# Second attention: values of two key tiles in a row, maxima over two banks at once, scores and exponentials in halves

## The edit

From the second quad on, maximum chunks go in pairs: two matmul groups into banks 0-1 or 4-5, and one reduction over both. Banks 4-5 are taken from the scores, which now always use banks 2-3, one bank per half (two heads); each half has its own semaphore count, its own exponential of 512 columns, and waits for the same half of the step before. The values of steps 2k and 2k+1 are weighed together in step 2k+2; the last tile of a quad is weighed alone in the first step of the next, so a quad has six double places and one single one. `step_work` and `chunk_room` count the weighing in the steps where it now is, and place the chunks in twos.

```diff
--- before.py
+++ after.py
@@ -57,6 +57,7 @@
 SROWS = len(STACK_Q) * DH
 VW = DH + 1
 CH = [(0, 401), (401, 400), (801, 400), (1201, 400)]
+MAX_PAIRS = [((0, 400), 401), ((801, 1201), 400)]
 MAGIC = float(1.5 * 2 ** 23)
 LN_EPS = 1e-5
 
@@ -127,17 +128,27 @@
     for quad in range(1, QUADS):
         first = (quad - 1) * KT - 2
         window = range(max(0, first), first + KT)
-        work = [chunk_room(beside.get((i // KT, i % KT), [])) for i in window]
+        work = [chunk_room(beside.get((i // KT, i % KT), []), i) for i in window]
         done, placed = 0, 0
         for i, w in zip(window, work):
             done += w
-            until = round(NMAX * done / sum(work))
-            for n in range(placed, until):
+            until = 2 * round(NMAX * done / sum(work) / 2)
+            for n in range(placed, until, 2):
                 put(i, "max", quad, n)
             placed = until
     return beside
 
 
+def max_count(quad, n):
+
+    return n + 1 if quad == 0 else NMAX + (quad - 1) * NMAX // 2 + n // 2 + 1
+
+
+def max_bank(quad, n):
+
+    return 0 if max_count(quad, n) % 2 == 1 else 4
+
+
 def kind(job):
 
     return job[-1] if job[0] in ("tail", "query") else job[0]
@@ -148,22 +159,28 @@
     return 7 if b + 1 < B else {"turn_x": 5, "up": 0, "gate": 1, "down": 2, "expert": 3}.get(part, 7)
 
 
-def step_work(jobs):
+def weighed(i):
+
+    kt = i % KT
+    return (i - 1,) if kt == 0 and i >= KT else (i - 2, i - 1) if kt % 2 == 0 and kt else ()
+
+
+def step_work(jobs, i):
 
     cost = {"k": 8 * 401, "v": 16 * D, "out": 2 * 4 * P, "shift": 8 * P, "up": 16 * D, "down": 16 * D,
             "expert": 16 * D, "turn_x": 4 * 4 * P, "turn_o": 4 * P, "project": 4 * D, "gate": 4 * 4 * E,
             "turn_xq": 4 * P, "project_q": 4 * D, "turn_q": 4 * 4 * P}
-    return 4 * LQ + 4 * LQ + sum(cost.get(kind(j), 0) for j in jobs)
-
-
-def chunk_room(jobs):
+    return 4 * LQ + 4 * LQ * len(weighed(i)) + sum(cost.get(kind(j), 0) for j in jobs)
+
+
+def chunk_room(jobs, i):
 
     busy = {"out": 2 * 2 * D, "bias": 2 * 2 * D, "scale": 3 * 2 * D, "round": 4 * 2 * D, "project": 2 * 2 * D,
             "residual": 2 * 2 * D, "moments": 2 * 2 * D, "variance": 2 * D, "norm": 2 * 2 * D, "up": 2 * 2 * D,
             "gate": 2 * 2 * D, "down": 3 * 2 * D, "expert": 2 * 2 * D, "join": 4 * 2 * D, "q_moments": 3 * 2 * D,
             "q_variance": 2 * D, "q_norm": 3 * 2 * D, "q_scale": 6 * 2 * D, "q_round": 3 * 2 * D,
             "project_q": 6 * 2 * D}
-    return max(0, step_work(jobs) + 1969 - 0.6 * sum(busy.get(kind(j), 0) for j in jobs))
+    return max(0, step_work(jobs, i) + 1969 - 0.6 * sum(busy.get(kind(j), 0) for j in jobs))
 
 
 def beside_experts():
@@ -649,7 +666,7 @@
             heads = slice(4 * (quad % 2), 4 * (quad % 2) + 4)
             eng.wait_ge(*key_parts_out(max(s, 1)))
             if quad >= 4:
-                eng.wait_ge(sc_mm, KT * (quad - 3))
+                eng.wait_ge(sc_mm, 2 * KT * (quad - 3))
             for g, j in enumerate(STACK_K):
                 eng.dma_start(kst[g * DH:(g + 1) * DH, s % 2, heads],
                               kscr[s % 2, j].rearrange("(h d) k -> d h k", d=DH)[:, heads])\
@@ -1292,17 +1309,22 @@
 
                 b, s, u, c = quad // 4, quad // 2, n // len(CH), n % len(CH)
                 h = 4 * (quad % 4) + u // 2
-                ca = 8 * len(CH) * quad + n
                 if n == 0:
                     pe.wait_ge(*stacked(quad))
                     pe.wait_ge(q_stk[b], 96)
-                if ca >= 2:
-                    pe.wait_ge(mx_rdy, ca - 1)
-                a, m = CH[c]
                 q0 = b * LQ + (u % 2) * P
-                for r in range(0, P, width):
-                    last = mm(bank(ca % 2)[r:r + width, 0:m], qst[0:SROWS, h, q0 + r:q0 + r + width],
-                              kst[0:SROWS, s % 2, h % HALF, a:a + m], start=True, stop=True)
+                if quad == 0:
+                    if n >= 2:
+                        pe.wait_ge(mx_rdy, n - 1)
+                    spans = [(bank(n % 2), *CH[c])]
+                else:
+                    pe.wait_ge(mx_rdy, max(NMAX, max_count(quad, n) - 2))
+                    starts, m = MAX_PAIRS[c // 2]
+                    spans = [(bank(max_bank(quad, n) + k), a, m) for k, a in enumerate(starts)]
+                for bnk, a, m in spans:
+                    for r in range(0, P, width):
+                        last = mm(bnk[r:r + width, 0:m], qst[0:SROWS, h, q0 + r:q0 + r + width],
+                                  kst[0:SROWS, s % 2, h % HALF, a:a + m], start=True, stop=True)
                 last.then_inc(mx_mm, 1)
 
             def keep_busy(n):
@@ -1374,25 +1396,24 @@
                         pe.wait_ge(ld_ffn, 80)
                     if i == 1:
                         pe.wait_ge(v_ev, 2 * NV)
-                    if i >= 2:
-                        pe.wait_ge(ex_rdy, i - 1)
+                if i >= 1:
+                    pe.wait_ge(ex_rdy, 2 * i - 1 + first // 2)
                 for k in (first, first + 1):
                     h = 4 * (quad % 4) + k
                     width = QUARTER if quad in QUARTERED else P
                     for r in range(0, n, width):
                         z = min(r + width, n)
-                        last = mm(bank(2 + 2 * (i % 2), 2)[r:z, k * LQ:(k + 1) * LQ],
+                        last = mm(bank(2 + first // 2)[r:z, (k - first) * LQ:(k - first + 1) * LQ],
                                   kst[0:SROWS + 3, s % 2, h % HALF, kt * P + r:kt * P + z],
                                   qst[0:SROWS + 3, h, b * LQ:(b + 1) * LQ], start=True, stop=True)
-                if first == 2:
-                    last.then_inc(sc_mm, 1)
+                last.then_inc(sc_mm, 1)
 
             def weigh(i):
 
                 quad, kt = i // KT, i % KT
                 b = quad // 4
                 n = P if kt < KT - 1 else KLAST
-                pe.wait_ge(ex_rdy, i + 1)
+                pe.wait_ge(ex_rdy, 2 * i + 2)
                 if kt == 0:
                     pe.wait_ge(v_ev, NV * (b + 1))
                     if quad >= 1:
@@ -1521,7 +1542,7 @@
                     maxima = [j for j in jobs if j[0] == "max"]
                     others = [j for j in jobs if j[0] != "max"]
 
-                    total, count = step_work(others), len(maxima)
+                    total, count = step_work(others, KT * quad + kt), len(maxima)
                     passed = [0]
 
                     width = QUARTER if quad in QUARTERED else P
@@ -1537,11 +1558,10 @@
                         pace(2 * LQ)
                         scores(quad, kt, 2)
                         pace(2 * LQ)
-                        if quad or kt:
-                            weigh(KT * quad + kt - 1)
-                        pace(4 * LQ)
-                    elif quad == QUADS and kt == 0:
-                        weigh(STEPS - 1)
+                    for i in weighed(KT * quad + kt):
+                        if i < STEPS:
+                            weigh(i)
+                    pace(4 * LQ * len(weighed(KT * quad + kt)))
                     beside(others, pace)
                     while maxima:
                         max_scores(*maxima.pop(0)[1:], width)
@@ -1790,11 +1810,12 @@
                     if quad < QUADS:
                         i = KT * quad + kt
                         n = P if kt < KT - 1 else KLAST
-                        act.wait_ge(sc_mm, i + 1)
-                        if i >= 3:
-                            act.wait_ge(av_mm, i - 2)
-                        fn(pr[i % 3][0:n, :], bank(2 + 2 * (i % 2), 2)[0:n, :], ACT.Exp, scale=SCALE1)\
-                            .then_inc(ex_rdy, 1)
+                        for half in range(2):
+                            act.wait_ge(sc_mm, 2 * i + half + 1)
+                            if i >= 3 and half == 0:
+                                act.wait_ge(av_mm, i - 2)
+                            fn(pr[i % 3][0:n, 512 * half:512 * half + 512], bank(2 + half)[0:n, :], ACT.Exp,
+                               scale=SCALE1).then_inc(ex_rdy, 1)
                     if kt == 0 and 1 <= quad <= QUADS:
                         out_copy(quad - 1)
                     beside(quad, kt)
@@ -2120,12 +2141,16 @@
                     v.tensor_tensor(qpart[:, 2, :], qTf[:, :], qpart[:, 1, :], ALU.subtract).then_inc(qpart_rdy, 1)
 
             def max_chunk(quad, n):
-                m = CH[n % len(CH)][1]
-                ca = 8 * len(CH) * quad + n
-                dve.wait_ge(mx_mm, ca + 1)
-                v.tensor_reduce(mxc[quad % 2][:, n:n + 1], bank(ca % 2)[:, 0:m], AX_X, ALU.max).then_inc(mx_rdy, 1)
-                if n == 8 * len(CH) - 1:
-                    dve.wait_ge(mx_rdy, ca + 1)
+                c, ca = n % len(CH), max_count(quad, n)
+                dve.wait_ge(mx_mm, ca)
+                if quad == 0:
+                    made, into = bank(n % 2)[:, 0:CH[c][1]], mxc[0][:, n:n + 1]
+                else:
```

(5 more changed lines are left out.)

## The computation

```python
def _L1_xattn_ref(x, cond, wq, bq, wkv, bkv, wp, bp):
    q = _qdq(x) @ _qdq(wq).T + bq
    kv = cond @ wkv.T + bkv
    k, v = jnp.split(kv, 2, axis=-1)
    ...
    scale = 1.0 / np.sqrt(Dh)
    attn = jax.nn.softmax(jnp.einsum('bnhd,bmhd->bhnm', q, k) * scale, axis=-1)
    o = jnp.einsum('bhnm,bmhd->bnhd', attn, v).reshape(B, N, C)
    out = _qdq(o) @ _qdq(wp).T + bp
    return out
```

## The kernel as it stood

| | |
|---|---|
| time, median of 3 runs | 771.01 us (769.99 to 773.38) |
| the profiled execution's own time | 765.42 us |
| its span | 763.6 us |
| TensorE matmuls busy | 706.3 us, 92% |
| TensorE weight loads busy | 418.7 us, 55% |
| VectorE busy | 544.1 us, 71% |
| ScalarE busy | 385.8 us, 51% |
| GpSimd busy | 217.3 us, 28% |
| chain that ended last | PE 56%, DVE 21%, issue 13%, POOL 4%, DMA 3%, ACT 3% |
| maxima reduced (L2126) | 512 of 572 ns, 284.2 us |
| exponentials (L1796) | 208 of 1024 ns, 212.0 us |

### One profiled run, no edit

How to read it: one execution, slowest core, us unless ns; L and a number is a source line. 1 busy time by engine, 2 the same in 40 slices (tenths; PEclk the granted TensorE clock), 3 DMA queues, 4 the chain that set the end, 5 groups by cost and what they waited for, 6 DMA issues and landing times.

```text
span 763.6 us, 14426 instructions
## 1 busy us (share of the span) xinstructions
PE 706.3 (92%) x5643; PEld 418.7 (55%) x5643; DVE 544.1 (71%) x1200; ACT 385.8 (51%) x532; POOL 217.3 (28%) x212
## 2 busy tenths in 40 slices
PE   7999999989989899988998999989999999899986
PEld 4445767764878774435444545544545554355544
DVE  4977998553563428779888787777877777887814
ACT  2100443444644452566666664667674566564770
POOL 2398313131473126306007032005114003100000
PEclk9999999999999999999999999999999999999999
DMA  9900000203377869924744955702693800650000
GB/s 294 372 0 1 1 1 1 87 0 128 130 252 251 170 152 154 119 56 63 147 51 151 129 64 118 92 1 87 134 121 98 114 1 1 132 64 15 3 3 14
DMA packets 40366, 72.05 MB, mean 94 GB/s; under 512 B 6308, under 2 KB 27684, under 8 KB 39397
## 3 DMA queue, kind: packets, MB, share of 16 engines
q1 hardware_dynamic: 37416, 60.39, 37.1%
q0 software_dynamic: 2736, 9.07, 4.9%
q10 hardware_dynamic: 144, 1.64, 0.7%
HBM read 48.66 MB, written 22.42 MB: 93 GB/s over the span
## 4 chain that ended last, share of the span: by engine, by line
PE 56%; DVE 21%; issue 13%; POOL 4%; DMA 3%; ACT 3%; SPq 0%; POOLq 0%; DVEq 0%; ACTq 0%
PE ps L1304 11%; PE ps L1404 10%; PE ps L1384 7%; PE ps L1118 5%; DVE small L2126 5%; PE ps L1108 5%; PE ps L1218 2%; POOL r L790 2%; PE ps L1032 2%; PE ps L1075 2%; PE ps L1063 2%; DVE small L1936 1%; DVE r L1904 1%; DVE r L1911 1%; DVE r L1834 1%
## 5 line engine op out<-in xcount | busy, mean ns | idle before, releaser
L2126 DVE TENSOR_REDUCE small<-ps 128x1 f32<-128x400 f32 (+1 forms) x512 | 284.2, 572 | 81.2 <-PE ps L1304 74.8
L1796 ACT ACTIVATE r<-ps 128x1024 f32<-128x1024 f32 (+1 forms) x208 | 212.0, 1024 | 89.5 <-PE ps L1384 87.6
L1304 PE MATMUL ps<-r 96*128 96x400 bf16 (+3 forms) x689 | 171.5, 338 | 16.9 <-DVE small L2126 13.2
L1404 PE MATMUL ps<-r 128*17 128x256 f32 (+1 forms) x1664 | 130.0, 384 | 2.8 <-ACT r L1796 2.4
L1384 PE MATMUL ps<-r 99*128 99x256 bf16 (+3 forms) x1288 | 125.6, 272 | 0.4 <-ACT r L1774 0.4
L1304 PEld LDWEIGHTS ps<-r 96*128 96x128 bf16 (+1 forms) x689 | 49.8, 96 | 128.0 <-DVE small L2126 91.7
L1384 PEld LDWEIGHTS ps<-r 99*128 99x128 bf16 (+3 forms) x1288 | 83.5, 98 | 28.8 <-issue 4.2
L871 POOL TENSOR_TENSOR r<-r 128x401 bf16<-128x401 f32 (+3 forms) x72 | 66.4, 955 | 91.7 <-ACT r L1633 90.8
L1118 PE MATMUL ps<-wkvT,r 128*128 128x256 f32 (+1 forms) x208 | 55.1, 382 | 1.1 <-ACT r L1644 0.8
L1404 PEld LDWEIGHTS ps<-r 128*17 128x17 f32 (+1 forms) x1664 | 29.8, 95 | 47.0 <-issue 35.2
L1108 PE MATMUL ps<-r,wkvT 128*128 128x400 f32 (+1 forms) x128 | 52.2, 504 | 1.1 <-DVE x L1942 0.7
(11 more groups left out here) (260 smaller groups left out, 957.0 us busy)
## 6 DMA issues: line engine op xcount, KB each, us to landing
r<-kscr SPq DMA_DIRECT2D x90, 200.1 KB, 8.6
kscr<-r SPq DMA_DIRECT2D x18, 400.2 KB, 3.7
r<-in_ctx_dram SPq DMA_DIRECT2D x3, 1601.0 KB, 6.7
r<-xscr SPq DMA_DIRECT2D x14, 256.0 KB, 4.1
yscr<-r SPq DMA_DIRECT2D x14, 256.0 KB, 4.2
xscr<-hT SPq DMA_DIRECT2D x1, 2432.0 KB, 21.8
kscr<-r POOLq DMA_DIRECT2D x6, 400.2 KB, 4.4
r<-qscr SPq DMA_DIRECT2D x18, 128.0 KB, 5.1
```

The source lines that it names most:

```text
L1304: last = mm(bank(ca % 2)[r:r + width, 0:m], qst[0:SROWS, h, q0 + r:q0 + r + width], kst[0:SROWS, s % 2, h % HALF, a:a + m], start=True, st ...
L1404: last = mm(bank(6)[32 * k:32 * k + VW, 0:LQ], vx[0:n, b % 2, kt, h, :], pr[i % 3][0:n, k * LQ:(k + 1) * LQ], start=kt == 0, stop=kt == KT ...
L1796: fn(pr[i % 3][0:n, :], bank(2 + 2 * (i % 2), 2)[0:n, :], ACT.Exp, scale=SCALE1)\
L2126: v.tensor_reduce(mxc[quad % 2][:, n:n + 1], bank(ca % 2)[:, 0:m], AX_X, ALU.max).then_inc(mx_rdy, 1)
```

## Forecast, written ahead of the run

TensorE was taken to set the pace in the second attention. Losses of 20 us (bare pairs), 8 (copies) and 4 (last quad), less 10 (filled pairs) and 5 (quad ends), summed to +17 us: 788 us, range 764 to 808.

## Measured

Slower: a run takes 1.9% more time than it did.

The changed kernel takes 783.36 us (median of 10 runs, 780.68 to 789.27), the kernel before 768.47 us in the same sessions (764.74 to 773.38): a ratio of 1.0188, with a 95% interval of 1.0157 to 1.0219. It is some 15 us slower. The ratios leave out executions in which the chip was in its slower state, the medians take in all.

A forecast was written before the change was run, and what follows sets the result against it.

The forecast's parts named there:

- a saved change of form: Second attention, TensorE: entering and leaving the weighing's narrow form costs about 0.2 us; one saved in 96 step pairs, 20 us.
- The stall in a bare pair: Odd steps without weighing: TensorE waits about 0.7 us for exponentials, taking a bare pair from 2.9 to about 3.35 us.
- The net loss: Pairs of steps with no side work beside them: each loses 0.45 us, 20 us over 45 pairs.
- How many bare pairs: Second attention: 45 pairs of steps have no projections or transposes to hide the stall, losing 20 us in all.
- the last quad: End of the second attention, where no maxima are made: 4 us lost.
- A reduction over two banks: VectorE's maxima: one reduction over two banks takes 1.0 us, less than 2 x 0.572.
- 35 was reckoned: VectorE's reductions of maxima: about 35 us of its time saved, mostly off the path.
- the 5 us which this was to give back: Quad ends, where TensorE waits for VectorE's reductions: perhaps 5 us of the saved VectorE time returns.
- The 50 filled pairs: Pairs with projections or transposes beside the odd step: stall hidden, each gains 0.2 us, 10 us in all.
- the 8 us for copies that delay an exponential: Key and value copies that delay the exponential: 8 us lost.

## Review

### Why the prediction was right, and which terms of its sum were off

**The cause.** The forecast was a slower kernel, +17 us: the scores of each half have only one bank left, so in steps that weigh no values TensorE would wait for the exponential to empty it. The kernel became 15 us slower (783.4 against 768.5 us), and that wait is the main cause. With three quarters of each exponential's columns left out and all else as it was, the changed kernel fell to 757.9 us, 25.5 us less; the same cut in the kernel before took 4.7 us. So the wait costs about 21 us. These medians come from two sessions; by the ratios to the kernel before in each session it is about 27 us. Without the wait the change would be a small gain: with the exponentials cut short in both, the changed kernel took 757.9 us and the kernel before 765.9, which is 8 us or 1% more.

**It takes both halves of the change.** With each tile's values weighed alone again, but the scores still on one bank for each half, the exponentials split and the maxima over two banks, the kernel took 767.4 us against 769.8 of the kernel before. A bare step (one with only its two maximum chunks, its scores and its weighing) took 1.45 us in both. The weighing (0.56 us) was what TensorE did while ScalarE emptied the bank. Moved out of every second step, it no longer fills that time, and when it comes, doubled, ScalarE has nothing to do for 1.06 us. In a version with weighing in twos and a reduction for each chunk, giving the scores their second pair of banks back was worth some 18 us (819.1 to 800.7 us).

**What weighing in twos saves.** The weighing uses a narrow form of the array (17 columns in each of four groups), and the prediction put a saved change of form at 0.2 us. Without the wait a bare pair of steps takes 2.66 us against 2 x 1.45 = 2.90, so 0.24 us; two weighings in a row take 0.99 us where two apart take 2 x 0.56. The Trainium skill, in "TensorEngine Tiling (Array Packing)", section Key Properties, says that changing the tiling mode drains TensorE. The trace agrees in direction: a chunk after a weighing took 0.28 us, a chunk after scores 0.17. Over 96 pairs 0.24 us would be 23 us, an estimate; but with short exponentials in both kernels the whole change gained only 8 us. Where the rest went is not shown, beyond 2.5 us of waits at the quads' ends (20.6 against 18.1 us in those two runs).

**The stall in a bare pair** was put at 0.7 us and the pair at 3.35 us (its own terms, 2.9 - 0.2 + 0.7, give 3.4). It measured 3.23 - 2.66 = 0.57 us and 3.23 us. The term was mis-sized: the prediction took 2 x 0.598 us for the two half exponentials of a step, and four in a row take 2.17 us, so 1.08 us for two, since the second begins before the first has ended. The net loss is thus 0.33 us a bare pair where 0.45 was reckoned. The Trainium skill, in "ScalarE: Activation LUTs", section Rules for kernel authors, budgets about 0.3 us and 0.83 ns an element for an activation whose bias is a pointer operand; by that 512 columns are 0.73 us, an estimate. The exponentials here read no bias in the profile, and took 0.595 us.

**How many bare pairs.** The prediction counted 45. In the chain of the changed kernel from 306 to 760 us the stall of a bare pair, with its 0.24, 0.25 and 0.60 us about the exponential, stands 30 times, 5 of them in the last quad, where no maxima are made. So the count too was too high, as far as the chain shows it; 30 x 0.57 = 17 us, an estimate, is near the 21 us above. In the last quad a pair took 2.68 us against 2.18 before, some 3 us over six pairs, where 4 was reckoned.

**VectorE.** A reduction over two banks was estimated at 1.0 us; it took 0.99. The group fell by 33.9 us (284.2 to 250.3) where 35 was reckoned. The step that failed is the 5 us which this was to give back where TensorE waits at the quads' ends. The last reduction of a quad is followed on VectorE by a short chain that makes the row shift of the next quad from the maxima, and TensorE's waits moved from the reductions (the first line, before) to that chain (the second, after; total, times, longest):

```profile
PE ps L1304 <- DVE small L2126: 13.0, 18, 2.3
PE ps L1385 <- DVE nst L2162: 15.4, 11, 2.7
```

With the smaller parts, 4.3 us for the row shift before, and 2.5 us for the reductions and 3.0 us behind VectorE's output work after, that is 17.3 us before and 20.9 us after, no gain. With each tile weighed alone and the reductions still over two banks, these waits were 10.7 us. So the reductions over two banks did give some of it back, and weighing in twos, with the placement of the chunks that goes with it, took it away; how it does so is not shown.

**The clock.** A part of the 15 us came with a lower granted clock, a term that the sum did not have. At a granted clock of 0.987 the changed kernel took 780.3 to 781.2 us, and at 0.986 to 0.988 the kernel before took 769.8 to 771.8 us in the sessions of the experiments: 10 us apart. So some 4 to 5 us, an estimate, go with the clock. The wait stands at equal clocks too: at 0.989 the changed kernel took 780.7 us with full and 756.5 us with short exponentials.

**What the experiments got wrong.** Weighing in twos with the old banks and a reduction for each chunk was to take 750 us and took 807.3 us. The chunks were still placed in twos, which two banks do not carry: the second waits 0.59 us for the first one's reduction, right after the double weighing. So it isn't shown what weighing in twos would give with single maxima spread evenly. With chunks in twos, four banks for them and one reduction over two, taken together, matter: with both 783.4 us, with neither 819.1 us.

**Left open, and luck.** The way of the loss was foreseen, but that the sum, +17 us, came so near the measured 15 is in part luck. The stall and the count of bare pairs were both too high, the 5 us from VectorE did not come and the clock was not in it. The 50 filled pairs gaining 0.2 us each and the 8 us for copies that delay an exponential were not measured by themselves.

### What to carry to other kernels

When work is batched on the engine that sets the pace, look at what it used to cover: a buffer that was deep enough with the work spread can be too shallow when it comes in lumps. Before giving up a second buffer, lay the refill loop (make, read, hand back) beside the least work that the pacing engine has in any one step, not beside the average step. And an experiment that undoes one part must also undo what was fitted to it, here the placement in twos, or it measures a new wait.

### What the runs showed of the hardware

TensorE's granted clock fell behind some of its waits. At a quad's end in the changed kernel TensorE stood still 1.59 us for the row shift that VectorE makes from the maxima, and was 0.79 us busy in the stretch of 2 us about it. Then the granted clock fell to half, 1.2 of 2.4 GHz. The columns are the stretch, its length, busy time and instructions of TensorE, its weight loads, VectorE, ScalarE and GpSimd, then the granted clock, DMA share and GB/s:

```profile
657.00:659.00 2.00, 0.79 (x10) 0.63 (x11) 1.93 (x3) 0.68 (x3) 2.00 (x4) 1.00 0.00 0
659.00:661.00 2.00, 2.00 (x22) 0.88 (x20) 0.99 (x1) 1.95 (x3) 0.84 (x1) 0.72 0.16 62
661.00:663.00 2.00, 2.00 (x10) 0.89 (x7) 0.79 (x1) 0.00 (x0) 0.00 (x0) 0.50 1.00 394
663.00:665.00 2.00, 2.00 (x19) 0.98 (x17) 1.50 (x3) 1.55 (x4) 0.00 (x0) 0.93 0.41 159
```

A double weighing, 0.99 us elsewhere, took 1.67 us on the chain there. The kernel before waited as long at the same quad's end, 1.62 us, and kept 1.00 in this execution, so the fall doesn't follow from the length of the wait alone.

From one execution to another of the same kernel the granted clock differed, and the time with it: the kernel before took 763.1 us at 1.000 and 774.6 us at 0.982. At the median the changed kernel had 0.984, the kernel before 0.990 in the sessions of the experiments. That is a part of the loss and not its main cause: the version that weighs each tile alone had a lower granted clock in its profiled execution than the changed kernel in its own (0.982 against 0.987), and took 769.8 us there against 780.8.
